# A graph kernel: 56 of 160 edge columns placed by one-hot matmuls, and a count loop unrolled with all its copies on ACT

## The chip, the core and the metric

The kernel runs on one core of a Trainium2 chip. The core has five engines with a queue of instructions each: PE (TensorE, matmuls), DVE (VectorE), ACT (ScalarE), POOL (GpSimd) and SP (which only issues DMAs here). They wait for one another by semaphores. SBUF and PSUM are on-chip memories of 128 partitions; PSUM has eight banks, and matmuls write there. The metric is the device time of one execution in microseconds (us).

## The reference

The program is two layers over one graph with 1250 nodes and 20000 edges, sorted by destination. Each layer is a graph attention network and a mixture of experts, both added to the node features `x` (1250 x 512). What the change touches serves the attention of the first layer and the edge counts of the second:

```python
edge_index = jnp.stack([src, dst])
x = x + _L0_gnn_ref(_layernorm(x), edge_attr_2, ..., edge_index)      # 3 rounds over the edges
x = x + _L0_ffn_ref(_layernorm(x)[None], ...)[0]                       # 8 experts, 2 for each token
x = x + _L1_gnn_ref(_layernorm(x), edge_index, ...)                    # 2 rounds, 4 heads
x = x + _L1_ffn_ref(_layernorm(x)[None], ...)[0]
# in _L0_gnn_ref, for each of 3 rounds:
cnt = segment_sum(ones, dst);  mean_ea = segment_sum(edge_attr, dst) / maximum(cnt, 1)[:, None]
m = leaky_relu(xl[src2] + xr[dst2] + ea2 @ We[k], 0.2);  logit = m @ att[k]
out = segment_sum(xl[src2] * segment_softmax(logit, dst2)[:, None], dst2)
```

Every edge has a record of four numbers: the source node, the destination node, and two edge attributes.

## The kernel before

Nodes lie in 10 tiles of 128. Edges are put in order of destination tile: 88 "supers" of 256 slots each, every super with edges of one node tile, in all 176 tiles of 128 slots. The input lies as 125 partitions x 160 columns (`EP`, `EK`). DVE computes for every edge its slot number (the routing, L1314 to L1362) and builds a record of four numbers (`r_rec`).

**The scatters.** POOL writes the records to their slots in DRAM, one column of 125 edges with each indirect DMA (`scatter`, L624 to L640): 160 of them, in groups of eight between two buffers, each group behind two small copies and a wait for the group of the same buffer before it. The DRAM table is cleared first, with -1 as destination of unused slots. SP waits for all of them (L482) and reads the table back as `slots`, 128 partitions x 176 tiles x 4 numbers. In POOL's queue the addition of the output bias (L709, ten instructions) stands behind the scatters.

**Beside them** DVE, PE and ACT do the layer norm and the two projections of the first round (`xl`, `xr`). DVE then waits for `slots` (L1506), clears the table `ep`, fills it with the edge attributes split into three bf16 parts (`attr_parts`, L1872: three casts for each part, to three columns) and starts the count loop.

**The count loop** (22 steps of 8 tiles, in two half-steps of two supers) makes three things for all rounds: the transposed one-hots of the destinations (`Oht`), the transposed attributes, and the counts of edges for each pair of source and destination node, 1280 columns wide. For a half-step DVE builds one-hots of four tiles over the destinations (`ohr`, L1526) and, for each of two supers, two one-hots over the 1280 sources (`soh`, L1534). PE transposes the former (L1064), sums attributes (L1068), and multiplies one-hot by one-hot into count banks: half 0 in banks 4 and 5, half 1 in banks 6 and 7, eight matmuls for a super (L1080). There is one set of count banks, and the counts run on through the whole loop, so each super's banks are copied out to the table `running` (at a place that a register load from `nidx` gives) before the next super's matmuls touch them. A half-step has four such copies: ACT does three (`keep_running`, L822), behind its three copies of the transposed tables (L834 to L836), and DVE the fourth (L1521): super 1, half 1. In DVE's queue that copy stands between the next half-step's `ohr` and its `soh`. PE waits for `soh` (L1073) and for the copy of the same half (L1075). DVE may overwrite a `soh` pair when PE counts up `s_cs`.

The loops on PE, ACT and DVE are hardware loops over 22 steps, with addresses in registers. Behind the loop DVE sums up the attributes of the self-loops, and the first round over the edges starts: gathers by POOL, matmuls by PE and vector work by DVE, written out without loops.

Of the kernel before, what the change touches and what calls it, by code (L numbers as in the profile page):

```python
# [13 lines left out]
P = 128  # L14
N, E, D = 1250, 20000, 512
NT = -(-N // P)
# [5 lines left out]
TILES = 2 * NSUP  # L22
COLS = TILES + NT
UN = 8
STEPS = TILES // UN
# [104 lines left out]
def build(nc, a, out):  # L130
    ctx = ExitStack()
    with ctx:
# [74 lines left out]
        r_gf, r_pos, r_row = carve(ROf, EK), carve(ROf, EK), carve(ROf, EK)  # L207
        r_posi, r_rowi = carve(ROf, EK).bitcast(I32), carve(ROf, EK).bitcast(I32)
        r_reset, r_oh, r_inc, r_t = (carve(ROf, GE) for _ in range(4))
        r_rec = carve(ROf, 4 * EK)  # L210
        r_pad = carve(ROf, 4 * TILES)
# [125 lines left out]
        s_soh = sem("s_soh")  # L337
        s_cs = sem("s_cs")
        s_cm = [sem("s_cm0"), sem("s_cm1")]
# [38 lines left out]
        s_idx = sem("s_idx")  # L378
        s_pass = sem("s_pass")
        s_pool = sem("s_pool")  # L380
        s_g = [sem(f"s_g{q}") for q in range(SLOTS)]
# [70 lines left out]
        def _(sp):  # L452
# [18 lines left out]
            for k in range(3):  # L471
# [148 lines left out]
        def _(pool):  # L620

            pool.wait_ge(s_route, 1)
            pool.wait_ge(s_padst, 16)
            def scatter(i, again):  # L624
                for h in range(2):
# [3 lines left out]
                    pool.tensor_copy(sci[0:EP, 8 * h:8 * h + 8], r_rowi[0:EP, bass.ds(i * 16 + 8 * h, 8)]).then_inc(s_sccopy, 1)  # L629
                    pool.tensor_copy(scr[0:EP, 32 * h:32 * h + 32], r_rec[0:EP, bass.ds(i * 64 + 32 * h, 32)]).then_inc(s_sccopy, 1)  # L630
# [7 lines left out]
            scatter(0, False)  # L638
            with pool.Fori(1, EK // 16) as i:
                scatter(i, True)  # L640

# [110 lines left out]
        def _(act):  # L752
# [178 lines left out]
        def _(pe):  # L931
# [103 lines left out]
            for k in range(3):  # L1035
# [11 lines left out]
                if k == 0:  # L1047

                    pe.wait_ge(s_ev, NT)
                    pe.sem_inc(s_btc, 2)  # L1050
                    pe.sem_inc(s_bt, 2)
                    pe.sem_inc(s_cs, 2)
# [212 lines left out]
        def _(dve):  # L1265
# [222 lines left out]
            for k in range(3):  # L1488
# [15 lines left out]
                if k == 0:  # L1504

                    dve.wait_ge(s_slots, 16)  # L1506
                    dve.wait_ge(s_proj, NT)
                    do(v.memset(ep, 0.0))
                    settle()
                    do(v.memset(ep[:, :, 18], 1.0))  # L1510
                    attr_parts(v, do, settle, ep, slots[:, 0:TILES, :], Lal[:, 0:TILES])
                    settle()
# [3 lines left out]

                    def keep_running(i, s):

                        n = dve.value_load(nidx[0:1, bass.ds(i * 4 + s, 1)], min_val=0, max_val=NT - 1)
                        dve.wait_ge(s_cm[1], i * 4 + s + 1)  # L1520
                        v.tensor_copy(running[:, bass.ds(n * NP + HALF, HALF)], PS[:, 3072:3072 + HALF]).then_inc(s_cev[1], 1)  # L1521

                    def one_hots(i, first):
                        for h in range(2):
# [12 lines left out]
                    one_hots(0, True)  # L1537
                    with dve.Fori(1, STEPS) as i:
                        one_hots(i, False)
                    keep_running(STEPS - 1, 3)  # L1540
                    for half in range(2):
# [332 lines left out]
def attr_parts(v, do, settle, to, slots, rest):  # L1874

    for c in range(2):
        src = slots[:, :, 2 + c]
        for a in range(3):
            cols = [to[:, :, c * 9 + a * 3 + b] for b in range(3)]
            for col in cols:  # L1880
                do(v.tensor_copy(col, src))
            settle()
            if a < 2:
                do(v.tensor_tensor(rest, src, cols[0], ALU.subtract))
                settle()
                src = rest
# [41 lines left out]
```

## Time and profile before

| | |
|---|---|
| three runs | 4032.01, 4037.03, 4037.14 us (median 4037.03) |
| profiled execution | 4032.53 us, of which the span of its instructions is 4030.7 us |
| busy | PE 3145.7 us (78%), DVE 2256.1 (56%), ACT 1046.9 (26%), POOL 973.5 (24%) |
| granted TensorE clock, mean | 0.907 |

A row of the timeline gives the start (us from the span's start), the length, the engine, the line of the kernel, the operation, output <- inputs, shapes, and how many like instructions are merged in the row; in brackets, how long the engine was idle before it and what released it. Two instructions of one engine overlap a little: the next starts before the one before has written its last result.

### The profile page before, as it was taken

Reading aid. Unit: us, or ns where it says so; the run is one execution under the profiler, and the core shown is the slowest. Engines: PE = TensorE matmul, PEld = TensorE weight load, DVE = VectorE, ACT = ScalarE, POOL = GpSimd, SP = SyncE. Lnnn points to the kernel's source line nnn. Section 1 sums busy time; section 2 is a strip of 40 time slices with the busy share of each in tenths; the row PEclk is TensorE's granted clock in tenths of the full one; section 3 lists DMA queues with packets and bytes.
Section 4 is the critical chain, followed back from the end, with each engine's and each line's share of the span. In section 5 each row is a group of like instructions: output and inputs, shape, how many; then the busy total and the mean of one; then the engine's idle time right before and its main releaser. Section 6 shows DMA issues by size and latency. Waiting matters only on the chain.

```text
span 4030.7 us, 44017 instructions
## 1 busy us (share of the span) xinstructions
PE 3145.7 (78%) x12459; PEld 1772.3 (44%) x12583; DVE 2256.1 (56%) x5144; ACT 1046.9 (26%) x2453; POOL 973.5 (24%) x1360
## 2 busy tenths in 40 slices
PE   5205659996799967999639999978199965997998
PEld 2102325664356643566424444434066424654444
DVE  5207679997799976999820000015666246643233
ACT  0004524443034430344301111103166104640000
POOL 5770016661266612566220000010000000000000
PEclk9658979998899988999859999988599987997999
DMA  3010025442244422444358888851300111000000
GB/s 77 2 16 19 0 77 139 133 131 63 71 127 131 135 70 65 125 133 132 79 192 310 302 312 316 303 211 56 153 1 1 49 47 53 1 29 24 21 31 36
DMA packets 145470, 420.52 MB, mean 104 GB/s; under 512 B 19361, under 2 KB 24200, under 8 KB 144521
## 3 DMA queue, kind: packets, MB, share of 16 engines
q1 hardware_dynamic: 93385, 262.69, 17.8%
q0 software_dynamic: 51760, 152.37, 14.4%
q10 hardware_dynamic: 144, 3.28, 0.2%
q8 instruction: 85, 1.39, 0.1%
q14 instruction: 96, 0.79, 0.1%
HBM read 387.91 MB, written 30.19 MB: 104 GB/s over the span
## 4 chain that ended last, share of the span: by engine, by line
PE 40%; DVE 10%; issue 5%; ACT 3%; DMA 1%; POOL 1%; DVEq 0%; POOLq 0%; SPq 0%; PEldq 0%; ACTq 0%
PE PS L1136 9%; PE PS L1215 6%; PE PS L1152 5%; PE PS L1007 4%; PE PS L1252 3%; PE PS L1259 3%; DVE RO L1766 3%; PE PS L973 3%; ACT RB L922 2%; PE PS L1225 2%; DVE RB L1791 1%; DVE RO L1753 1%; DVE RO L1785 1%; PE PS L974 1%; PE PS L1110 1%
## 5 line engine op out<-in xcount | busy, mean ns | idle before, releaser
L698 POOL DMA_INDIRECT XRT<-xl_d,idxr x423 | 415.6, 982 | 181.4 <-issue 116.4
L1215 PE MATMUL PS<-RA,RB 128*128 128x257 f32 x1600 | 401.0, 396 | 60.4 <-DVE RB L1791 56.9
L973 PE MATMUL PS<-XRT,RO 128*128 x1518 | 419.7, 383 | 25.4 <-DVE RW L1432 9.8
L1007 PE MATMUL PS<-XRT,RW 128*128 128x257 f32 x1692 | 411.6, 384 | 22.1 <-DVE RA L1469 19.4
L1215 PEld LDWEIGHTS PS<-RA,RB 128*128 128x128 f32 x1600 | 289.1, 191 | 172.1 <-DVE RB L1791 100.1
L1007 PEld LDWEIGHTS PS<-XRT,RW 128*128 128x128 f32 x1692 | 314.5, 190 | 88.3 <-issue 17.2
L1435 DVE SCALAR_TENSOR_TENSOR RW<-RW,RB 128x512 f32<-128x512 f32 x528 | 342.3, 685 | 0.0
L1432 DVE TENSOR_TENSOR RW<-PS,XRT 128x512 f32<-128x512 f32 x423 | 281.2, 686 | 12.8 <-PE PS L974 0.5
L1710 DVE TENSOR_TENSOR RA<-XRT,PS 128x512 f32<-128x512 f32 x54 | 37.1, 687 | 415.4 <-ACT XRT L859 415.4
L1469 DVE SCALAR_TENSOR_TENSOR RA<-RA,first,PS 128x514 f32 x264 | 197.3, 747 | 63.8 <-PE PS L1007 63.6
L807 ACT ACTIVATE RW<-RW 128x128 f32<-128x128 f32 x528 | 228.1, 478 | 0.3
L973 PEld LDWEIGHTS PS<-XRT,RO 128*128 128x128 bf16 x1584 | 144.1, 98 | 182.8 <-issue 21.4
L1187 PE MATMUL PS<-RW,XRT 128*128 128x512 f32 x480 | 208.0, 592 | 1.6 <-ACT XRT L769 1.6
L1044 PE MATMUL PS<-RW,XRT 128*128 128x512 f32 x480 | 207.2, 594 | 0.0
L634 POOL DMA_INDIRECT slots_d<-RO x160 | 191.5, 1197 | 61.0 <-issue 43.7
L974 PE MATMUL PS<-RW 128*128 128x512 bf16 x528 | 201.4, 381 | 0.1
L1136 PE MATMUL PS<-RW,XRT 128*128 128x512 f32 x448 | 199.6, 599 | 0.7 <-ACT XRT L853 0.7
L922 ACT ACTIVATE RB<-XRT,al 128x384 f32<-128x384 f32 (+1 forms) x240 | 156.0, 650 | 151.2 <-PE PS L1215 151.2
L1152 PE MATMUL PS<-XRT 128*128 128x512 f32 x432 | 190.0, 592 | 0.7 <-ACT XRT L864 0.7
L801 ACT ACTIVATE RW<-cf,slots 128x128 f32<-128x128 f32 x528 | 181.9, 391 | 18.3 <-PE PS L1007 8.8
L947 PE MATMUL PS<-cf,RA 128*128 128x128 f32 x240 | 53.1, 384 | 167.5 <-DVE RA L1289 119.1
L1136 PE MATMUL PS<-RA,XRT 128*128 128x512 f32 x416 | 182.9, 593 | 0.7 <-ACT XRT L853 0.7
(312 smaller groups left out, 4555.6 us busy)
## 6 DMA issues: line engine op xcount, KB each, us to landing
XRT<-in_L_ffn_w_down SPq DMA_DIRECT2D x27, 2048.0 KB, 12.0
RW<-in_L_ffn_w_gate SPq DMA_DIRECT2D x14, 2048.0 KB, 8.6
RW<-in_L_ffn_w_up SPq DMA_DIRECT2D x14, 2048.0 KB, 13.3
RA<-in_L_ffn_w_gate SPq DMA_DIRECT2D x13, 2048.0 KB, 8.7
RA<-in_L_ffn_w_up SPq DMA_DIRECT2D x13, 2048.0 KB, 13.4
XRT<-m_d SPq DMA_DIRECT2D x16, 640.0 KB, 9.0
RW<-in_L_ffn_W SPq DMA_DIRECT2D x16, 512.0 KB, 4.7
xl_d<-RA SPq DMA_DIRECT2D x6, 1290.0 KB, 6.1
```

The source lines that it names most:

```text
L698: pool.indirect_dma_start(ring[u % (2 * SLOTS)], None, table, bass.IndirectOffsetOnAxis(ap=index, axis=0)).then_inc(s_g[c % SLOTS], 16)
L807: last = act.activation(wring[:, t % 4, :], wring[:, t % 4, :], ACT.Relu, scale=Wn[:, span(i, 2 * SLOTS, t, 1)], bias=Wt[:, span(i, 2 * SL ...
L922: act.activation(wts[c % 3][:, 0:w], srow[h][:, t0:t0 + w], ACT.Exp, bias=al2[:, 3, h, n:n + 1]).then_inc(s_ee, 1)
L973: mmul(b, onehots(i, t, 1), xr3f[:, bass.ds(n * (3 * D) + part * D, D)], start=(part == 0), stop=False)
L974: mmul(b, eaT[:, span(i, SLOTS * 2 // 4 * P, t // 4 * P, P)], wez[:, t % 4, :], start=False, stop=True).then_inc(s_z, 1)
L1007: last = mmul(bank(5 + half, HS), wring[:, t % 4, :], ring[t % (2 * SLOTS)][:, HS * half:HS * half + HS], start=(j == 0), stop=(j == 1))
L1136: last = mmul(bank(2 * h + side), xgT[:, u, c, :], wt[:, c, 512 * h:512 * h + 512], start=(c == 0), stop=(c == KC - 1))
L1152: last = mmul(bank(7), hidT[:, c, :], wd[u][:, c, :], start=(c == 0), stop=(c == HB0 - 1))
L1187: last = mmul(bank(2 * (n % 2) + side), xTg[:, c, n * P:n * P + P], w[:, c, 512 * side:512 * side + 512], start=(c == 0), stop=(c == kc - 1))
L1215: last = mmul(bank(4 * (g % 2) + j, C + 1), wts[c % 3][:, j * P:j * P + P], hx4[:, s, h, :], start=(s == 0), stop=(s == NT - 1))
L1432: v.tensor_tensor(zr[:, j, :], bank((2 * c + j) % 3), ring[(2 * c + j) % (2 * SLOTS)][:, 0:D], ALU.add).then_inc(s_zd, 1)
L1435: v.scalar_tensor_tensor(zr[:, j, :], zr[:, j, :], 0.0, att, ALU.max, ALU.mult, accum_out=Rt[:, span(i, 2 * SLOTS, 2 * c + j, 1)]).then_in ...
```

## The change

Four edits.

- **Products beside scatters.** The first 56 columns (`BYPE`) are no longer scattered; POOL scatters 104. For each of the 56, DVE makes a one-hot over the position in the tile (`m_pos`, 128 wide) and over the tile number (`hot`, 176 wide), and multiplies the latter by nine numbers of the edge: source / 128, source mod 128, destination + 1, and two attributes in three bf16 parts each. PE multiplies `m_pos` by these nine rows (five matmuls) and sums all 56 columns up in five banks. `m_pos` and `m_tile` have three buffers.
- **Merge.** ACT copies the five banks to SBUF (`m_sum`); DVE puts parts together, and adds them to the slots that were read back.
- **The count loop** is written out for all 22 steps on PE, ACT and DVE. All four copies of a half-step are ACT's. `s_cs` goes; DVE waits for the count matmuls of the super before last instead.
- **`attr_parts`** writes three columns with one cast over 176 x 3 elements.

```diff
+BYPE = 56
+FIELDS = 9
@@ sp
-                        sp.wait_ge(s_scat[h], EK // 2 * 16)
+                        sp.wait_ge(s_scat[h], (EK - BYPE + 8 * (1 - h)) // 16 * 8 * 16)
@@ pool
-            with pool.Fori(1, EK // 16) as i:
-                scatter(i, True)
+            with pool.Fori(1, (EK - BYPE) // 16) as i:
+                scatter(i, True, 2)
+            if (EK - BYPE) % 16:
+                scatter((EK - BYPE) // 16, True, 1)
@@ act
-                    with act.Fori(0, STEPS) as i:
+                    act.wait_ge(s_pp, BYPE)
+                    for f in range(0, FIELDS, 2):
+                        n = min(2, FIELDS - f)
+                        last = act.copy(m_sum[:, f:f + n, :], bank(f // 2, n * TILES).rearrange("p (f t) -> p f t", t=TILES))
+                    last.then_inc(s_pc, 1)
+                    for i in range(STEPS):
...
-                            for q, half in ((0, 0), (0, 1), (1, 0)):
+                            for q, half in ((0, 0), (0, 1), (1, 0), (1, 1)):
                                 keep_running(i, h, q, half)
@@ pe
+                    for c in range(BYPE):
+                        pe.wait_ge(s_pm, 2 * c + 2)
+                        for f in range(0, FIELDS, 2):
+                            n = min(2, FIELDS - f)
+                            last = mmul(bank(f // 2, n * TILES), m_pos[c % 3][0:EP, :], m_tile[c % 3][0:EP, f:f + n, :].rearrange("p f t -> p (f t)"),
+                                        start=(c == 0), stop=(c == BYPE - 1))
+                        last.then_inc(s_pp, 1)
+                    pe.wait_ge(s_pc, 1)
...
-                    with pe.Fori(0, STEPS) as i:
+                    for i in range(STEPS):
...
-                                pe.sem_inc(s_cs, 1)
@@ dve
-                    dve.wait_ge(s_slots, 16)
...
+                    for c in range(BYPE):
+                        if c >= 3:
+                            dve.wait_ge(s_pp, c - 2)
+                        v.tensor_scalar(m_pos[c % 3][rows], m_iota[rows, 0:P], m_val[rows, 9, c:c + 1], None, ALU.is_equal)
+                        hot = m_hot[c % 2][rows]
+                        v.tensor_scalar(hot, m_iota[rows], m_val[rows, 10, c:c + 1], None, ALU.is_equal).then_inc(s_pm, 1)
+                        dve.wait_ge(s_pm, 2 * c + 1)
+                        for f in range(FIELDS):
+                            last = v.tensor_scalar(m_tile[c % 3][rows, f, :], hot, m_val[rows, f, c:c + 1], None, ALU.mult)
+                        last.then_inc(s_pm, 1)
                     dve.wait_ge(s_proj, NT)
                     do(v.memset(ep, 0.0))
...
+                    dve.wait_ge(s_pc, 1)
+                    for c in (3, 6):
+                        do(v.tensor_tensor(m_sum[:, c, :], m_sum[:, c, :], m_sum[:, c + 1, :], ALU.add))
...
+                    dve.wait_ge(s_slots, 16)
...
+                    for to, c in ((1, 2), (2, 3), (3, 6)):
+                        do(v.tensor_tensor(slots[:, 0:TILES, to], slots[:, 0:TILES, to], m_sum[:, c, :], ALU.add))
...
-                            if not (first and h == 0):
-                                keep_running(i, 2 * h - 1)
                             for q in range(2):
-                                dve.wait_ge(s_cs, i * 4 + 2 * h + q + 1)
+                                if i * 4 + 2 * h + q >= 2:
+                                    dve.wait_ge(s_cm[1], i * 4 + 2 * h + q - 1)
@@ attr_parts
-            cols = [to[:, :, c * 9 + a * 3 + b] for b in range(3)]
-            for col in cols:
-                do(v.tensor_copy(col, src))
+            at = c * 9 + a * 3
+            do(v.tensor_copy(to[:, :, at:at + 3], src.unsqueeze(2).to_broadcast([P, src.shape[1], 3])))
```

The order of the instructions shows it in three places. On DVE, behind the first round's projections (L1298 and L1300 split `xr`), before:

```order
L1298 CAST XRT<-PS 128x512
L1300 TENSOR_TENSOR XRT<-PS,XRT 128x512
L1508 MEMSET RW 128x2816
L1510 MEMSET RW 128x176
L1881 CAST RW<-slots 128x176 x3
L1884 TENSOR_TENSOR Lal<-slots,RW 128x176
```

and now, the last two of 56 columns and the merge (lines are those of the changed file; L1562 is `m_pos`, L1564 `hot`, L1567 the nine products):

```order
L1567 TENSOR_SCALAR RO<-RO 125x176 x9
L1562 TENSOR_SCALAR RO<-RO 125x128
L1564 TENSOR_SCALAR RO<-RO 125x176
L1567 TENSOR_SCALAR RO<-RO 125x176 x9
L1570 MEMSET RW 128x2816
L1572 MEMSET RW 128x176
L1575 TENSOR_TENSOR RO<-RO 128x176 x2
L1576 SCALAR_TENSOR_TENSOR RO<-RO 128x176
L1579 TENSOR_TENSOR RO<-RO 128x176 x2
L1581 CAST RO<-slots 128x176
L1583 TENSOR_TENSOR RO<-RO 128x176
L1585 TENSOR_TENSOR slots<-slots,RO 128x176 x3
```

Between the projections and the clearing of `ep`, where DVE had only a wait, stand 25 small instructions and 56 x 11 for the products.

On ACT, from the second copy of a half-step to the next half-step's table copies, before (L822 is the copy, L820 the register load ahead of it, L834 the first table copy):

```order
L822 COPY XRT<-PS 128x640
L820 ISA
L820 TENSOR_LOAD nidx
L820 ISA x2
L821 REGISTER_ALU
L822 ISA
L822 COPY XRT<-PS 128x640
L831 REGISTER_ALU
L834 ISA
L834 COPY RO<-PS 128x512
```

and now (L839 is the copy, L837 the load, L856 to L858 the table copies):

```order
L839 COPY XRT<-PS 128x640
L837 TENSOR_LOAD nidx
L837 ISA x2
L839 ISA
L839 COPY XRT<-PS 128x640
L837 TENSOR_LOAD nidx
L837 ISA x2
L839 ISA
L839 COPY XRT<-PS 128x640
L856 COPY RO<-PS 128x512
L857 COPY RW<-PS 128x128
L858 COPY XRT<-PS 128x64
```

A fourth copy with its load stands ahead of the table copies.

On DVE, one half-step of the count loop, before (L1526 and L1528 fill `ohr`, L1521 is the copy, L1534 the one-hots over the sources):

```order
L1526 TENSOR_TENSOR RW<-cf,slots 128x512
L1528 ISA
L1528 COPY RW<-RW 128x128
L1519 ISA
L1519 TENSOR_LOAD nidx
L1519 ISA x2
L1521 ISA
L1521 COPY XRT<-PS 128x640
L1532 REGISTER_ALU
L1534 REGISTER_ALU
L1534 TENSOR_SCALAR RW<-RB,Lal 128x1280
```

and now (L1598, L1600 and L1605):

```order
L1598 TENSOR_TENSOR RW<-cf,slots 128x512
L1600 COPY RW<-RW 128x128
L1605 TENSOR_SCALAR RW<-RB,Lal 128x1280
L1605 TENSOR_SCALAR XRT<-RB,Lal 128x1280
L1605 TENSOR_SCALAR RW<-RB,Lal 128x1280 x2
```

The copy and its load are gone from between `ohr` and the one-hots over the sources.

## Rows read from the trace of the kernel before

**Rows 1.** Two stretches: busy us (count) of PE, PEld, DVE, ACT, POOL; clock; DMA share, GB/s.
```profile
125.00:300.00 175.00, 0.63 (x2) 0.00 (x0) 4.68 (x8) 0.00 (x0) 134.98 (x136) 0.51 0.09 5
318.00:545.00 227.00, 142.04 (x1082) 78.12 (x1104) 149.11 (x310) 128.34 (x264) 0.00 (x0) 0.94 0.00 0
```

**Rows 2.** Waits summed, 318 to 545 us: who waited, for whom; us, times, longest.
```profile
DVE XRT L1521 <- PE PS L1080: 77.8, 44, 4.0
PE PS L1080 <- DVE XRT L1534: 63.8, 43, 1.6
```

**Rows 3.** Timeline of DVE from the projections' end to the first one-hot.
```profile
129.94 0.69 DVE L1300 TENSOR_TENSOR XRT<-PS,XRT 128x512 bf16<-128x512 f32 x1
...
300.85 2.40 DVE L1508 MEMSET RW<- 128x2816 uint32 x1 [170.22 <-DMA slots<-slots_d]
303.78 4.39 DVE L1881 CAST RW<-slots 128x176 bf16<-128x176 f32 x1 [0.53 <-issue]
...
309.05 0.47 DVE L1884 TENSOR_TENSOR Lal<-slots,RW 128x176 f32<-128x176 f32 x1
309.55 1.32 DVE L1881 CAST RW<-Lal 128x176 bf16<-128x176 f32 x3
...
318.30 0.69 DVE L1526 TENSOR_TENSOR RW<-cf,slots 128x512 bf16<-128x512 f32 x1
```

**Rows 4.** Timeline of POOL: first and last of 160 scatters, and the bias additions.
```profile
36.92 1.38 POOL L634 DMA_INDIRECT slots_d<-RO  x1 [1.04 <-issue]
...
294.23 1.18 POOL L634 DMA_INDIRECT slots_d<-RO  x1 [0.30 <-issue]
295.52 12.23 POOL L709 TENSOR_TENSOR RA<-RA,RB 128x512 f32<-128x512 f32 x10
```

**Rows 5.** Timeline: a layer norm's DVE work beside a scatter, and without POOL.
```profile
47.80 5.00 DVE L1289 TENSOR_SCALAR RA<-XRT,mv,rstd 128x512 f32<-128x512 f32 x10
...
50.11 1.55 POOL L634 DMA_INDIRECT slots_d<-RO  x1 [0.91 <-POOL RO L630]
...
2028.25 4.65 DVE L1289 TENSOR_SCALAR RA<-XRT,mv,rstd 128x512 f32<-128x512 f32 x10
```

**Rows 6.** DVE with a scalar per partition: groups (busy us, mean ns) and timeline.
```profile
L1534 DVE TENSOR_SCALAR RW<-RB,Lal 128x1280 bf16<-128x1280 f16 x132 | 68.4, 546 | 0.0
L1578 DVE TENSOR_SCALAR RW<-RW,cf 128x512 bf16<-128x512 bf16 x12 | 3.4, 349 | 0.1
...
540.66 1.01 DVE L1534 TENSOR_SCALAR RW<-RB,Lal 128x1280 bf16<-128x1280 f16 x2
568.40 1.14 DVE L1578 TENSOR_SCALAR RW<-RW,cf 128x512 bf16<-128x512 bf16 x4
```

**Rows 7.** Timeline of the count loop: ACT's start, one half-step, the last copy.
```profile
321.99 0.59 ACT L834 COPY RO<-PS 128x512 bf16 x1 [264.40 <-PE PS L1068]
...
396.18 0.59 ACT L834 COPY RO<-PS 128x512 bf16 x1 [0.35 <-PE PS L1068]
...
396.82 0.23 ACT L836 COPY XRT<-PS 128x64 f32 x1
...
398.41 1.35 ACT L822 CAST XRT<-PS 128x640 f32 x2 [1.37 <-PE PS L1080]
...
399.25 1.28 PE L1080 MATMUL PS<-RW 128*128 128x512 bf16 x8 [0.42 <-ACT XRT L822]
...
400.08 0.69 ACT L822 CAST XRT<-PS 128x640 f32 x1 [0.32 <-PE PS L1080]
...
543.93 0.82 DVE L1521 CAST XRT<-PS 128x640 f32 x1 [2.26 <-PE PS L1080]
```

**Rows 8.** Timeline of PE in a dip of the clock, the same matmuls and transposes.
```profile
409.13 2.29 PE L1080 MATMUL PS<-RW 128*128 128x512 bf16 x8 [0.42 <-ACT XRT L822]
...
411.21 0.74 PE L1064 MATMUL PS<-cb,RW 128*128 128x128 bf16 x5
```

**Rows 9.** A stretch of the first round, columns as in rows 1.
```profile
650.00:700.00 50.00, 49.64 (x260) 31.20 (x263) 47.32 (x117) 20.82 (x67) 31.93 (x49) 1.00 0.49 130
```

More of the change, by code:

```diff
@@ L208, in build @@
         r_posi, r_rowi = carve(ROf, EK).bitcast(I32), carve(ROf, EK).bitcast(I32)
+        at_free = at[0]
         r_reset, r_oh, r_inc, r_t = (carve(ROf, GE) for _ in range(4))
+        at_end = at[0]
+        at[0] = at_free
+        m_val = carve(ROf, (FIELDS + 2) * BYPE).rearrange("p (f k) -> p f k", k=BYPE)
+        m_iota = carve(ROf, TILES // 2).bitcast(BF16)
+        m_pos = [carve(ROf, P // 2).bitcast(BF16) for _ in range(3)]
+        m_tile = [carve(ROf, FIELDS * TILES // 2).bitcast(BF16).rearrange("p (f t) -> p f t", t=TILES) for _ in range(3)]
+        m_hot = [carve(ROf, TILES // 2).bitcast(BF16) for _ in range(2)]
+        m_sum = carve(ROf, FIELDS * TILES).rearrange("p (f t) -> p f t", t=TILES)
+        assert at[0] <= at_end
+        at[0] = at_end
         r_rec = carve(ROf, 4 * EK)
@@ L337, in build @@
         s_soh = sem("s_soh")
-        s_cs = sem("s_cs")
         s_cm = [sem("s_cm0"), sem("s_cm1")]
@@ L379, in build @@
         s_pass = sem("s_pass")
+        s_pm = sem("s_pm")
+        s_pp = sem("s_pp")
+        s_pc = sem("s_pc")
         s_pool = sem("s_pool")
@@ L623, in _, with scatter @@
             pool.wait_ge(s_padst, 16)
-            def scatter(i, again):
-                for h in range(2):
+            def scatter(i, again, halves):
+                for h in range(halves):
                     if again:
@@ L628, in scatter @@
                     pool.sem_inc(s_pass, 1)
[L629 to L630 removed]
+                    pool.tensor_copy(sci[0:EP, 8 * h:8 * h + 8], r_rowi[0:EP, bass.ds(i * 16 + (8 * h + BYPE), 8)]).then_inc(s_sccopy, 1)
+                    pool.tensor_copy(scr[0:EP, 32 * h:32 * h + 32], r_rec[0:EP, bass.ds(i * 64 + (32 * h + 4 * BYPE), 32)]).then_inc(s_sccopy, 1)
                     pool.wait_ge(s_sccopy, i * 4 + 2 * h + 2)
@@ L636, in scatter @@
                             scr[0:EP, 32 * h + 4 * j:32 * h + 4 * j + 4], None).then_inc(s_scat[h], 16)
-            scatter(0, False)
-            with pool.Fori(1, EK // 16) as i:
-                scatter(i, True)
+            scatter(0, False, 2)
+            with pool.Fori(1, (EK - BYPE) // 16) as i:
+                scatter(i, True, 2)
+            if (EK - BYPE) % 16:
+                scatter((EK - BYPE) // 16, True, 1)
             F = Steps(pool, s_pool)
@@ L1504, in _ @@
                 if k == 0:
-                    dve.wait_ge(s_slots, 16)
+                    mine = slice(0, BYPE)
+                    val = lambda f: m_val[rows, f, :]
+                    rec3 = r_rec.rearrange("p (k c) -> p k c", c=4)
+                    do(v.tensor_copy(m_iota[:, 0:P], iota))
+                    do(v.tensor_scalar(m_iota[:, P:TILES], iota[:, 0:TILES - P], float(P), None, ALU.add))
+                    do(v.tensor_copy(val(9), r_li[rows, mine]))
+                    do(v.tensor_copy(val(10), r_gi[rows, mine]))
+                    do(v.tensor_scalar(r_dst[rows, mine], r_src[rows, mine], 7, None, ALU.arith_shift_right))
+                    do(v.tensor_scalar(r_posi[rows, mine], r_src[rows, mine], 127, None, ALU.bitwise_and))
+                    do(v.tensor_scalar(val(2), rec3[rows, mine, 1], 1.0, None, ALU.add))
+                    settle()
+                    do(v.tensor_copy(val(0), r_dst[rows, mine]))
+                    do(v.tensor_copy(val(1), r_posi[rows, mine]))
+                    part, left = m_pos[0][rows, 0:BYPE], r_pos[rows, mine]
+                    for c in range(2):
+                        src = rec3[rows, mine, 2 + c]
+                        for a3 in range(3):
+                            settle()
+                            do(v.tensor_copy(part, src))
+                            settle()
+                            do(v.tensor_copy(val(3 + 3 * c + a3), part))
+                            if a3 < 2:
+                                do(v.tensor_tensor(left, src, part, ALU.subtract))
+                                src = left
+                    settle()
+                    for c in range(BYPE):
[8 more added lines that the diff above has]
+                        last.then_inc(s_pm, 1)
                     dve.wait_ge(s_proj, NT)
@@ L1510, in _ @@
                     do(v.memset(ep[:, :, 18], 1.0))
+                    dve.wait_ge(s_pc, 1)
+                    for c in (3, 6):
+                        do(v.tensor_tensor(m_sum[:, c, :], m_sum[:, c, :], m_sum[:, c + 1, :], ALU.add))
+                    do(v.scalar_tensor_tensor(m_sum[:, 0, :], m_sum[:, 0, :], float(P), m_sum[:, 1, :], ALU.mult, ALU.add))
+                    settle()
+                    for c in (3, 6):
+                        do(v.tensor_tensor(m_sum[:, c, :], m_sum[:, c, :], m_sum[:, c + 2, :], ALU.add))
+                    dve.wait_ge(s_slots, 16)
+                    do(v.tensor_copy(m_sum[:, 1, :], slots[:, 0:TILES, 0].bitcast(I32)))
+                    settle()
+                    do(v.tensor_tensor(m_sum[:, 0, :], m_sum[:, 0, :], m_sum[:, 1, :], ALU.add))
+                    for to, c in ((1, 2), (2, 3), (3, 6)):
+                        do(v.tensor_tensor(slots[:, 0:TILES, to], slots[:, 0:TILES, to], m_sum[:, c, :], ALU.add))
+                    settle()
+                    do(v.tensor_copy(slots[:, 0:TILES, 0].bitcast(I32), m_sum[:, 0, :]))
+                    settle()
                     attr_parts(v, do, settle, ep, slots[:, 0:TILES, :], Lal[:, 0:TILES])
@@ L1515, in _, with one_hots @@
                     dve.wait_ge(s_iota, 16)
[L1517 to L1523, printed above, removed]
+                    def one_hots(i):
                         for h in range(2):
@@ L1535, in one_hots @@
                                 last.then_inc(s_soh, 1)
[L1537 to L1540, printed above, removed]
+                    for i in range(STEPS):
+                        one_hots(i)
                     for half in range(2):
@@ L1878, in attr_parts @@
         for a in range(3):
-            cols = [to[:, :, c * 9 + a * 3 + b] for b in range(3)]
-            for col in cols:
-                do(v.tensor_copy(col, src))
+            at = c * 9 + a * 3
+            do(v.tensor_copy(to[:, :, at:at + 3], src.unsqueeze(2).to_broadcast([P, src.shape[1], 3])))
             settle()
             if a < 2:
-                do(v.tensor_tensor(rest, src, cols[0], ALU.subtract))
+                do(v.tensor_tensor(rest, src, to[:, :, at], ALU.subtract))
                 settle()
```

1 line of the change is left out of this document (removed).

## The prediction

> **What bounds the kernel now.** The busy time by stretches comes first. Between 125 and 300 us PE works 0.63 us and DVE 4.68 us, while POOL is busy 134.98 us [rows 1]: the reader is to see a core that waits for one engine. In the count loop that follows, 318 to 545 us, no engine is full: of 227 us PE is busy 142, DVE 149, ACT 128 [rows 1]. The sum of the waits says what turns there: DVE's copy of a count bank waits 77.8 us for PE, and PE waits 63.8 us for DVE's one-hots [rows 2]. That is a ring of latencies, so what counts is how long one turn of it takes.
>
> The timeline then gives the ends of the first stretch. DVE finishes the projections at 129.94 + 0.69 = 130.6 us, and its next instruction starts at 300.85, after 170.22 us of waiting for the DMA that reads the slots back [rows 3]. POOL's 160 scatters run from 36.92 to 294.23 + 1.18 = 295.4 us: 258.5 us, 1.616 us each [rows 4]. The first one-hot of the count loop starts at 318.30 [rows 3]; the loop's last copy ends at 543.93 + 0.82 = 544.75 [rows 7].
>
> **Scatters.** 56 of 160 columns leave POOL, so 104 remain: 104 x 1.616 = 168 us, an end at 205 us if nothing disturbs them.
>
> **What DVE takes on.** Some 25 small instructions prepare the values; at 0.2 us each, between nothing and the 0.47 us of a subtraction over 176 elements [rows 3], this is 5 us (0 to 12), and the product loop begins at 135.6. For each column DVE issues one comparison over 128 elements, one over 176, waits for the second, and issues nine multiplications over 176. Four such multiplications of 512 bf16 elements with a scalar per partition took 1.14 us and one alone lasts 349 ns, so one starts (1140 - 349) / 3 = 264 ns after the other; of the one-hots over 1280 elements two took 1.01 us and one lasts 546 ns, so 464 ns [rows 6]. The line through both is 130 ns plus 0.26 ns an element: 164 ns at 128 and 176 ns at 176. The awaited comparison costs its whole duration, 349 - 336 x 0.26 = 262 ns, and about 40 to start the next. One column: 0.164 + 0.30 + 9 x 0.176 = 2.05 us. 56 columns: 115 us, an end at 250.4 us undisturbed. PE's five matmuls of a column cover 1584 columns; at the count loop's 1.28 us for eight matmuls of 2560 columns [rows 7] that is 0.8 us, and 1.4 us at the rate of the dip (2.29 us for the same eight [rows 8]): under 2.05 us at either clock level, so PE hides behind DVE and its three buffers never run out.
>
> **The two disturb each other.** When DVE ran ten SBUF-to-SBUF instructions beside the scatters, the scatter took 1.55 us where it otherwise takes 1.18; the ten took 5.00 us, and 4.65 us later on without POOL [rows 4, 5]. I read +0.34 us for a scatter and about 0.17 us of DVE time for each scatter (0.35 us over two). By 135.6 us 61 scatters are out; 43 meet the product loop: 43 x 0.34 = 15 us, so POOL's scatters end at 220, and DVE loses 43 x 0.17 = 7 us. Then POOL runs the ten additions of the output bias, 12.23 us, which stand behind the scatters in its queue. In the run before they hit a DVE cast, which lasted 4.39 us and was over only with the additions [rows 3, 4]; now they fall into the product loop, and I charge all 12 us. Product loop's end: 250.4 + 7 + 12 = 270 us. Bounds: 250 (no disturbance) and, for POOL held off altogether, the first rival.
>
> The Trainium skill speaks against this change (SBUF — State Buffer, section "SBUF: two separate sides"): while DVE runs an instruction in a mode that uses both ports, GpSimd is locked out of the shared pair and cannot write descriptors; it gives about 620 ns alone and 3100 ns beside such a copy. By that factor of five a scatter would take some 6 us, an estimate from that page, 18 of the 43 would get out during the loop, the rest after it, and the count loop would start near 313 us. The row shows 1.55 against 1.18 us, far less, and I go by the row [rows 4, 5].
>
> **From the products to the first one-hot.** Before, 300.85 to 318.30 us = 17.45 us [rows 3]. Out of it go the clearing of the table (now beside PE's last matmuls and ACT's copies; 303.78 - 300.85 = 2.9 us), the 3.9 us in which the cast was held (4.39 against 0.44, a third of the 1.32 us that three take), and six groups of three strided casts at 1.32 us that become six casts of 528 elements. Such a cast is not in the trace: between 0.44 us and the 1.32 us of three [rows 3]; I take 0.75, as its three elements lie together: -3.4 us. In come PE's last column and the hop, 1.0 us; ACT's five copies out of PSUM, 0.4 us each, between its 0.59 us for 512 and 0.23 us for 64 elements [rows 7], 2.0 us; and nine additions and copies over 176 columns at the subtraction's 0.46 us, 4.1 us [rows 3]. The slots, read back by about 226 us, are there. 17.45 - 2.9 - 3.9 - 3.4 + 3.0 + 4.1 = 14.4 us. First one-hot: 270 + 14.4 = 284.4 instead of 318.3: **34 us gained**, bounds -24 (first rival) to +54.
>
> **The count loop.** It has 44 half-steps: 226.5 us, of which 3.7 pass before ACT's first copy at 321.99 [rows 7], 5.06 us each. What goes is DVE's turn: a copy of 0.82 us, behind which the two pairs of one-hots stood in DVE's queue, behind which PE stood. DVE keeps one-hot building (0.69 us for the four tables [rows 3], a small copy, and two pairs of 1.01 us: some 2.9 us a half-step), and runs one pair ahead, so it leaves the ring. ACT gets the fourth copy. What is late next is the ring of ACT and PE over one count bank: copy 0.69 us; 0.15 us to PE (398.41 + 0.69 to 399.25); 0.83 us until ACT may start (399.25 to 400.08): 1.67 us a turn [rows 7]. A half-step has two turns. Between its own two pairs of copies it is that ring, 1.67 us. From the second pair on it is ACT's queue: two copies 1.31 us (1.35 us for two, the next can start a little sooner) and the three table copies (396.18 to 396.82 + 0.23, 0.87 us), 2.18 us, while PE transposes and counts beside them. The register load ahead of each copy is in the 1.35 us for two, which had one between them. Together 3.85 us; 44 x 3.85 + 3.7 = 173 us, a gain of 53. The dips of the clock cost about 1 us each (2.29 against 1.28 us [rows 7, 8]); with seven or eight dips as now I keep back 3 us: **50 us gained**. Bounds: nothing (third rival) and 57. The branch instructions that go lie beside other engines' waits; I count them at nothing, below 0.3 us a step at most.
>
> **Sum.** Span 4030.7 us, profiled execution 4032.5 us. 34 + 50 = 84 us; all that follows waits for the end of the loop in the same order, so it moves with it. 4032.5 - 84 = 3948.5; the median of the runs before, 4037.0, lies 4.5 us above the profiled one, and between the two I say **3950 us**. Its own range is 3920 to 3980.
>
> **Rivals.**
> 1. POOL is held off as long as DVE multiplies. For it: the cast that waited for a whole series of POOL's [rows 3]. Against it: scatters of 1.55 us beside ten DVE instructions in a row [rows 5]. 43 scatters would run after 250.4: 320 us; bias additions until 332; casts after that: one-hots at about 342, a loss of 24. Total -24 + 50: 4006 us.
> 2. The change doesn't get the fast product that I read: one element a cycle, four times 0.26 ns. Then 56 x (0.264 + 0.44 + 9 x 0.315) = 198 us, products end at 334 without port trouble, one-hots at 348: -30 + 50, 4012 us. Against it: the same operation in rows 6.
> 3. PE stays at the lower clock level (1.2 GHz) in the count loop after 160 us of thin work. Eight matmuls in 2.29 us, twice, and 0.74 us of transposes [rows 8]: 5.3 us a half-step, no gain there: 3998 us. Against it: a granted clock of 0.94 in a loop now as thin [rows 1]; the stretch before it was at 0.51.
> 4. Slower than before: the straight-line loop starves for instructions. Place: PE and ACT in the 44 half-steps. Price: DVE once stood 0.53 us on nothing shown (303.25 to 303.78, "issue" [rows 3]); with five such gaps a half-step 44 x 5 x 0.53 = 117 us, 4032.5 - 84 + 117 = 4066 us; it decides from four a half-step on (93 us). Against it: straight-line matmuls keep PE busy 49.64 of 50 us with 260 of them and 263 weight loads [rows 9].
>
> **Chances.** Forecast 0.69; first rival 0.12, second 0.06, third 0.08, fourth 0.05. What a measurement can tell from no change is about 0.2%, 8 us. Rivals 1 to 3 are faster by more; I leave 0.02 for two of them together, which lands within 8 us. Faster 0.93, same 0.02, slower 0.05. The range for 8 in 10, 3915 to 4007, takes in the undisturbed case (20 us below the forecast), third and first rival.
>
> **What would show it.** After: scatters near 1.5 us during the products and the last one at 210 to 225 us; nine multiplications 0.18 us apart, a column in 2.1 us; first one-hot at 280 to 290; one-hots 3.8 to 4.0 us apart, PE waiting for ACT and no longer for DVE. A scatter of over 3 us, a product of 0.3 us, or half-steps of 5 us would each make the sum wrong at its own place; a later stage that grows would make it wrong elsewhere.

## The result, and the profile after

The changed kernel takes 3939.64 us, the median of 4 runs (3938.9 to 3940.32), against 4035.4 us (4032.01 to 4037.14) of 4 runs of the kernel before beside it: a ratio of 0.9764 [0.9747, 0.9781], 96 us less. The span fell from 4030.7 to 3936.9 us. Three marks of the timelines split these 93.8 us: the first one-hot came at 283.46 instead of 318.30 us (34.8 us), the count loop lasts 168.5 instead of 226.5 us (58.0), and what follows it, 3484.9 instead of 3486.0 us, gave 1.0.

The busy time by stretches, in the columns of [rows 1]: the products, the first microseconds of the count loop and the rest of the loop.

```profile
125.00:270.00 145.00, 82.57 (x276) 32.10 (x275) 142.11 (x649) 0.00 (x0) 73.88 (x72) 0.51 0.11 25
283.00:292.00 9.00, 7.68 (x39) 3.68 (x40) 5.38 (x14) 3.55 (x7) 0.00 (x0) 0.51 0.00 0
292.00:452.00 160.00, 124.59 (x1066) 68.18 (x1064) 114.71 (x253) 142.86 (x302) 0.00 (x0) 1.00 0.01 1
```

Where POOL worked alone, DVE is now full: 142 of 145 us. In the loop ACT is the fullest engine, 143 of 160 us, and the granted clock is 1.00.

The timeline of POOL: its last scatter, and the additions of the output bias that stand behind it.

```profile
204.08 1.19 POOL L649 DMA_INDIRECT slots_d<-RO  x1 [0.30 <-issue]
205.38 12.21 POOL L726 TENSOR_TENSOR RA<-RA,RB 128x512 f32<-128x512 f32 x10
```

The scatters end at 205.3 us, as if nothing ran beside them. The timeline of DVE, from the first small instruction behind the projections over a few columns to the first one-hot:

```profile
130.07 0.23 DVE L1537 CAST RO<-cf 128x128 bf16<-128x128 f32 x1
...
135.23 0.66 DVE L1562 TENSOR_SCALAR RO<-RO 125x128 bf16<-125x128 bf16 x1
...
135.97 1.81 DVE L1567 TENSOR_SCALAR RO<-RO 125x176 bf16<-125x176 bf16 x9
...
204.54 14.52 DVE L1567 TENSOR_SCALAR RO<-RO 125x176 bf16<-125x176 bf16 x9
...
219.44 1.66 DVE L1567 TENSOR_SCALAR RO<-RO 125x176 bf16<-125x176 bf16 x9
...
268.34 1.67 DVE L1567 TENSOR_SCALAR RO<-RO 125x176 bf16<-125x176 bf16 x9
270.54 2.40 DVE L1570 MEMSET RW<- 128x2816 uint32 x1 [0.53 <-issue]
273.47 0.53 DVE L1575 TENSOR_TENSOR RO<-RO 128x176 f32<-128x176 f32 x1 [0.53 <-ACT RO L849]
...
277.24 0.56 DVE L1949 CAST RW<-slots 128x528 bf16<-128x528 f32 x1
...
283.46 0.69 DVE L1598 TENSOR_TENSOR RW<-cf,slots 128x512 bf16<-128x512 f32 x1
```

Preparing the values took 5.2 us (130.07 to 135.23). 30 columns start between 135.97 and 204.54, 2.29 us each, beside the scatters; 24 between 219.44 and 268.34, 2.04 us each, with POOL idle. The one between them, 14.90 us from 204.54 to 219.44, is the one that meets the bias additions. With 40 columns, all of them beside scatters (the run bype40 below), a column takes (225.3 - 135.8) / 39 = 2.29 us again.

The waits of the count loop (who waited, for whom; us, times, longest), against [rows 2]:

```profile
PEld PS L1109 <- issue: 46.9, 50, 1.1
DVE RW L1605 <- PE PS L1109: 45.1, 47, 2.3
PE PS L1109 <- ACT XRT L839: 32.0, 44, 0.7
ACT XRT L839 <- PE PS L1109: 17.7, 47, 0.4
```

PE no longer waits for DVE but for ACT; DVE's wait is that for a free one-hot buffer, since it runs ahead. The first row, weight loads that waited for nothing shown, is taken up with the experiments. The timeline of ACT over a half-step, against [rows 7]:

```profile
380.10 1.35 ACT L839 CAST XRT<-PS 128x640 f32 x2 [0.38 <-PE PS L1109]
381.35 0.59 ACT L856 COPY RO<-PS 128x512 bf16<-128x512 bf16 x1
...
381.98 0.24 ACT L858 COPY XRT<-PS 128x64 f32<-128x64 f32 x1
382.09 1.33 ACT L839 CAST XRT<-PS 128x640 f32 x2
383.80 1.34 ACT L839 CAST XRT<-PS 128x640 f32 x2 [0.38 <-PE PS L1109]
...
450.62 1.34 ACT L839 CAST XRT<-PS 128x640 f32 x2 [0.38 <-PE PS L1109]
```

From 380.10 to 382.09 us ACT is never idle: its queue (work that stands back to back on one engine), 1.99 us. From 382.09 to 383.80, 1.71 us, its second pair must wait until PE has counted on the banks: the ring (a turn of copy, hop to PE, count and hop back). Together 3.70 us, where it was 5.06. The loop ends with the last copy at 450.62 + 1.34 = 451.96.

### The profile page after: what moved, and what is told of

It is laid out like the page before. It is cut to its first block, busy times and chain, and to the rows that moved or that the text cites. A ratio compares the mean times of both kernels' runs of the same rounds, so it can differ in the third digit from the quotient of the medians.

```text
span 3936.9 us, 43910 instructions
## 1 busy us (share of the span) xinstructions
PE 3231.0 (82%) x12863; PEld 1799.0 (46%) x12863; DVE 2359.3 (60%) x5727; ACT 1066.8 (27%) x2501; POOL 903.6 (23%) x1290
## 3 DMA queue, kind: packets, MB, share of 16 engines
q0 software_dynamic: 49968, 152.19, 14.4%
## 4 chain that ended last, share of the span: by engine, by line
PE 41%; DVE 10%; issue 5%; ACT 2%; DMA 1%; POOL 1%; DVEq 0%; POOLq 0%; SPq 0%; PEldq 0%; ACTq 0%
PE PS L1164 9%; PE PS L1243 6%; PE PS L1180 5%; PE PS L1029 4%; PE PS L1280 4%; PE PS L1287 4%; DVE RO L1835 3%; PE PS L995 3%; ACT RB L944 2%; PE PS L1253 2%; DVE RB L1860 1%; DVE RO L1822 1%; DVE RO L1854 1%; PE PS L996 1%; PE PS L1138 1%
## 5 line engine op out<-in xcount | busy, mean ns | idle before, releaser
L995 PE MATMUL PS<-XRT,RO 128*128 x1584 | 432.4, 382 | 22.2 <-DVE RW L1460 10.8
L881 ACT ACTIVATE XRT<-PS 128x512 f32<-128x512 f32 x54 | 32.3, 597 | 508.9 <-PE PS L1164 508.9
```

The lines of the kernel that those rows point to most:

```text
L995: mmul(b, onehots(i, t, 1), xr3f[:, bass.ds(n * (3 * D) + part * D, D)], start=(part == 0), stop=False)
```

## The experiments

Each edit is shown against the changed kernel, but for the first. For the loops the table gives the time from the first to the last of the 44 comparisons that fill `ohr`, one for each half-step, divided by 43; before it was (536.6 - 318.3) / 43 = 5.08, after it is (444.6 - 283.5) / 43 = 3.75.

| kernel | us | ratio to before | first one-hot | a half-step |
|---|---|---|---|---|
| the loop alone | 3975.52 | 0.9843 [0.9826, 0.9859] | 318.2 | 3.72 |
| the products alone | 4002.21 | 0.9908 [0.9891, 0.9924] | 284.7 | 5.14 |
| straight line, copy on DVE | 4001.81 | 0.9908 [0.9892, 0.9925] | 283.5 | 5.15 |
| loops, all copies on ACT | 3948.58 | 0.9777 [0.9761, 0.9793] | 283.5 | 3.91 |
| the change | 3939.64 | 0.9764 [0.9747, 0.9781] | 283.5 | 3.75 |
| bias additions spread | 3928.66 | 0.9731 [0.9715, 0.9747] | 270.8 | 3.74 |
| 40 columns | 3909.46 | 0.9683 [0.9667, 0.9699] | 252.8 | 3.73 |
| tables between the pairs | 3929.26 | 0.9731 [0.9715, 0.9748] | 285.2 | 3.47 |
| all three | 3888.23 | 0.9635 [0.9619, 0.9651] | 243.9 | 3.47 |

**Each half of the change by itself.** The kernel before with the new loop:

```diff
-                    with act.Fori(0, STEPS) as i:
+                    for i in range(STEPS):
...
-                            for q, half in ((0, 0), (0, 1), (1, 0)):
+                            for q, half in ((0, 0), (0, 1), (1, 0), (1, 1)):
...
-                                dve.wait_ge(s_cs, i * 4 + 2 * h + q + 1)
+                                if i * 4 + 2 * h + q >= 2:
+                                    dve.wait_ge(s_cm[1], i * 4 + 2 * h + q - 1)
```

> The kernel before with only the count loop changed: written out, all four copies of a half-step on ACT; all 160 columns scattered. My theory, two gains that add and don't touch: the loop gives all of its 58 us here too, half-steps of 3.70 us, 4035 - 58 = 3977 us (3973 to 3981). Rival, the loop is fast only because PE multiplies before it and the clock rises sooner: half-steps of 4 us and more, over 3988 us.

The changed kernel with the old loop:

```diff
-                    for i in range(STEPS):
+                    with act.Fori(0, STEPS) as i:
...
-                            for q, half in ((0, 0), (0, 1), (1, 0), (1, 1)):
+                            for q, half in ((0, 0), (0, 1), (1, 0)):
```

PE's and DVE's parts go back in the same way.

> The changed kernel with the count loop of before (hardware loops, DVE makes the fourth copy). My theory: first one-hot at 283.5 us as in the changed kernel, half-steps of 5.06 us as before: 3940 + 58 = 3998 us (3994 to 4002). Rival of the loop_alone run (the clock's history): half-steps under 4.8 us here, below 3988 us.

The loop alone took 63.2 us off its kernel before (4038.7 us), the products alone 36.5. The groups of those 44 comparisons in the two kernels (ns min/median/max, first to last start):

```profile
L1517 DVE TENSOR_TENSOR RW<-cf,slots x44: 682/684/694, 318.2 to 478.1; 128x512 bf16<-128x512 f32 x44
```

```profile
L1607 DVE TENSOR_TENSOR RW<-cf,slots x44: 680/684/691, 284.7 to 505.6; 128x512 bf16<-128x512 f32 x44
```

The first leaves the start where it was and shortens the loop, the second the reverse. Their sum, 99.7 us, is the 96 of the whole within the scatter of the runs, so the halves add up. Half-steps of 3.72 us without products before the loop also rule out the rival that the loop is fast only through PE's work ahead of it. The products alone came out 0.2 us above the range expected. They hold the merge and the one cast of `attr_parts` too, which no run took alone; by the traces six casts of 0.55 to 0.71 us stand where six groups of three took about 1.32 each, the hold left aside: some 4 us.

**The copy's engine, or the branches?** The new loop has two main edits in one, and a small one: the semaphore by which DVE learns that a one-hot buffer is free (`s_cs` before). The straight-line code with the fourth copy on DVE and the new semaphore:

```diff
-                            for q, half in ((0, 0), (0, 1), (1, 0), (1, 1)):
+                            for q, half in ((0, 0), (0, 1), (1, 0)):
...
+                            if i or h:
+                                keep_running(i, 2 * h - 1)
```

> The changed kernel, its count loop written out, but the fourth copy of a half-step back on DVE, ahead of the one-hots over the sources. My theory, the copy in DVE's queue made the ring long: half-steps of 4.9 to 5.1 us, 3940 + 53 to 61 = 3993 to 4001 us. Rival, the hardware loops' branches and address arithmetic cost the time: half-steps near 3.8 us, under 3950 us.

And the hardware loops with all copies on ACT, also with the new semaphore:

```diff
-                    for i in range(STEPS):
+                    with act.Fori(0, STEPS) as i:
...
-                    for i in range(STEPS):
+                    with pe.Fori(0, STEPS) as i:
...
-                    for i in range(STEPS):
-                        one_hots(i)
+                    one_hots(0, True)
+                    with dve.Fori(1, STEPS) as i:
+                        one_hots(i, False)
```

> The changed kernel with hardware loops on PE, ACT and DVE again, and all four copies on ACT. My theory: half-steps of 3.7 to 3.9 us, branches cost at most 0.3 us a step of two, so 3940 to 3950 us. Rival, the branches: 4.5 us and more a half-step, above 3975 us.

Without branches but with the copy on DVE nothing is gained over the products alone, 4001.81 against 4002.21 us (0.8 above the range expected), and the old pair of waits is back:

```profile
DVE XRT L1599 <- PE PS L1109: 77.1, 42, 4.6
...
PE PS L1109 <- DVE XRT L1613: 69.3, 42, 1.8
```

With branches and all copies on ACT nearly all is gained: 3948.58. The copy's engine is worth 62.2 us in the straight line (4001.81 - 3939.64), where nothing else differs, and 53.6 in the loops (4002.21 - 3948.58), where the semaphore changes with it. With the copies on ACT the straight line is worth 8.9 us by the medians, whose intervals of the ratio overlap, and 43 x (3.91 - 3.75) = 6.9 by the loops in the traces. Whether the copy could have stayed on DVE, behind the one-hots instead of ahead of them, was not run. Where the 6.9 us lie, ACT's timeline of the looped kernel shows over the two half-steps of a step, and one of its waits:

```profile
376.73 1.35 ACT L839 CAST XRT<-PS 128x640 f32 x2 [0.30 <-PE PS L1109]
...
378.87 1.34 ACT L839 CAST XRT<-PS 128x640 f32 x2
380.54 1.35 ACT L839 CAST XRT<-PS 128x640 f32 x2 [0.33 <-PE PS L1109]
...
382.42 0.24 ACT L858 COPY XRT<-PS 128x64 f32 x1
382.81 1.36 ACT L839 CAST XRT<-PS 128x640 f32 x2
384.47 1.36 ACT L839 CAST XRT<-PS 128x640 f32 x2 [0.30 <-PE PS L1109]
```

```profile
PEld PS L1109 <- issue: 49.1, 51, 1.2
```

Its queue takes 2.14 us in one half-step (376.73 to 378.87) and 2.27 in the next (380.54 to 382.81), instead of 1.99; its ring takes 1.67 and 1.66 instead of 1.71. Before the later pair ACT stands 0.15 us behind the last table copy (382.42 + 0.24 = 382.66, against 382.81); in the straight line the next copy starts 0.13 us before that one's end (381.98 + 0.24 = 382.22, against 382.09). The weight loads' time on nothing shown, 49.1 us here and 46.9 in the straight line, is no cost of the layout.

**POOL's additions beside DVE.** One addition for every four half-steps of the loop, instead of ten in a row during the products:

```diff
                     pool.wait_ge(s_tpc, NT * k + n + 1)
+                    if k == 0:
+                        pool.wait_ge(s_bt, 4 * n + 5)
                     pool.tensor_tensor(hin[:, n, :], hin[:, n, :], bout, ALU.add).then_inc(s_bo, 1)
```

> The changed kernel, with POOL's ten bias additions of the first round held back until the count loop, one every four half-steps. My theory, they hold DVE's products for the 12.8 us that one column lost, and DVE has about 1 us to spare in each half-step of the loop: first one-hot near 270.7 us, loop longer by 0 to 3 us, 3940 - 12.8 + 0 to 3 = 3927 to 3930 us. Rival, the hold only moves into the loop, whose one-hots are of the same kind of instruction: 3938 to 3942 us.

The column that had been held is an ordinary one, by DVE's timeline, and an addition in the loop takes POOL 1.27 us and holds DVE's two one-hots over the sources, 2.10 us where such a pair took 1.01 [rows 6]:

```profile
204.59 1.82 DVE L1569 TENSOR_SCALAR RO<-RO 125x176 bf16<-125x176 bf16 x9
...
257.89 2.40 DVE L1572 MEMSET RW<- 128x2816 uint32 x1 [0.54 <-issue]
```

```profile
296.95 2.10 DVE L1607 TENSOR_SCALAR RW<-RB,Lal 128x1280 bf16<-128x1280 f16 x2 [0.98 <-PE PS L1111]
```

```profile
297.43 1.27 POOL L728 TENSOR_TENSOR RA<-RA,RB 128x512 f32<-128x512 f32 x1 [13.46 <-PE PS L1099]
```

The table's clearing starts 12.65 us sooner (270.54 - 257.89), and the loop is no slower (3.74 us a half-step), so DVE had that time to spare: 11 us less in all, by the medians of two sets of runs and by the trace.

**Fewer columns.** The scatters had ended 65 us before the products; 16 columns go back to POOL:

```diff
-BYPE = 56
+BYPE = 40
```

> The changed kernel with 40 columns by products and 120 scattered. My theory, DVE's products set the start of the loop and POOL has 52 us to spare: products end near 227 us, scatters near 231, the bias additions then hold DVE's casts until 243.5, first one-hot near 252 us, a gain of 31: 3909 us (3905 to 3914). Rival, scatters and additions now stand in a row behind which the whole merge waits: one-hot at 263 us, 3920 us.

```profile
229.61 1.19 POOL L649 DMA_INDIRECT slots_d<-RO  x1 [0.30 <-issue]
230.91 12.22 POOL L726 TENSOR_TENSOR RA<-RA,RB 128x512 f32<-128x512 f32 x10
```

```profile
228.39 2.40 DVE L1570 MEMSET RW<- 128x2816 uint32 x1 [0.54 <-issue]
231.32 12.01 DVE L1575 TENSOR_TENSOR RO<-RO 128x176 f32<-128x176 f32 x1 [0.53 <-ACT RO L849]
...
252.79 0.69 DVE L1598 TENSOR_TENSOR RW<-cf,slots 128x512 bf16<-128x512 f32 x1
```

Scatters and products now end within 3 us of each other. The ten additions hold another instruction, an addition of 176 columns that took 0.53 us in the changed kernel: here 12.01.

**Why were the scatters not slowed?** Either DVE's instructions were too short to hold POOL up, or what slowed the scatter of [rows 5] was not DVE's work at all. Ahead of the products DVE multiplies by a scalar per partition: 21 times 512 f32 elements, then 20 times 1280 bf16, then 40 times 88 f32; this work is added, and none is left out.

```diff
+                    def probe(rounds, count, w, cast):
+                        at = lambda j: cast(RW[:, 4096 + w * j:4096 + w * j + w])
+                        for _ in range(rounds):
+                            for j in range(count):
+                                do(v.tensor_scalar(at(j + 1), at(0), cf[:, QSEL:QSEL + 1], None, ALU.mult))
+                            settle()
+                    probe(3, 7, 512, lambda r: r)
+                    probe(4, 5, 640, lambda r: r.bitcast(BF16))
+                    probe(1, 40, 88, lambda r: r)
```

> The changed kernel with 81 more DVE instructions ahead of the products, between SBUF and SBUF, on numbers that nothing uses: 21 of 512 f32 elements (about 0.46 us each), 20 of 1280 bf16 (0.46 us), 40 of 88 f32 (0.18 us), back to back beside the scatters; some 28 us more. My theory, a scatter waits for the DVE instruction that is under way, so the length of one counts: scatters of 1.5 us beside the first two kinds, 1.19 us beside the third, as beside the products. Rival, it is the f32 elements, or the two-ported mode as such: beside the bf16 ones 1.19 us, or beside the short ones 1.5 us.

DVE's groups by shape (busy us, mean ns), and POOL's timeline while they ran:

```profile
L1565 DVE TENSOR_SCALAR RW<-RW,cf 128x1280 bf16<-128x1280 bf16 x20 | 10.9, 609 | 0.1
L1565 DVE TENSOR_SCALAR RW<-RW,cf 128x512 f32<-128x512 f32 x21 | 9.3, 513 | 0.1
L1565 DVE TENSOR_SCALAR RW<-RW,cf 128x88 f32<-128x88 f32 x40 | 8.4, 338 | 0.0
```

```profile
144.12 1.45 POOL L649 DMA_INDIRECT slots_d<-RO  x1 [0.30 <-issue]
...
159.68 1.72 POOL L649 DMA_INDIRECT slots_d<-RO  x1 [0.30 <-issue]
...
163.24 1.19 POOL L649 DMA_INDIRECT slots_d<-RO  x1 [0.30 <-issue]
...
167.73 1.19 POOL L649 DMA_INDIRECT slots_d<-RO  x1 [0.30 <-issue]
```

Beside the two long forms a scatter is slowed: to between 1.36 and 1.45 us beside the f32 one (142.45 to 147.54), to between 1.38 and 1.72 beside the bf16 one (150.96 to 159.68). Beside the short one the first takes 1.23 (161.70) and all four after it 1.19, as alone (163.24 to 167.73). The first and the third form differ only in their length, so that decides. The kernel ran once, in 3971.57 us.

**ACT's queue, mended.** If a half-step is ACT's queue plus a ring in which ACT idles, work moved from the one into the other is free. Two of the three table copies go between the pairs:

```diff
-                            act.copy(eaT[:, bass.ds((i * 2 + h) * P, P)], tb[:, 512:640])
-                            act.copy(RT[:, bass.ds((i * 2 + h) * 64 + 1280, 64)], bank(2 + h, 64)).then_inc(s_btc, 1)
                             for q, half in ((0, 0), (0, 1), (1, 0), (1, 1)):
+                                if q == 1 and half == 0:
+                                    act.copy(eaT[:, bass.ds((i * 2 + h) * P, P)], tb[:, 512:640])
+                                    act.copy(RT[:, bass.ds((i * 2 + h) * 64 + 1280, 64)], bank(2 + h, 64)).then_inc(s_btc, 1)
```

> The changed kernel; of ACT's three table copies in a half-step the two small ones stand between the two pairs of count copies, where ACT waits for PE. My theory, a half-step is 1.99 us of ACT's queue and 1.71 us of the ring of one bank, with 0.38 us of idle ACT in the latter: the two copies (0.27 us) go into the idle time, half-steps of 3.45 us, 3940 - 11 = 3929 us (3927 to 3932). Rival, something else sets the turn (PE's order, DVE's one-hots): 3938 to 3942 us.

```profile
379.60 1.31 ACT L839 CAST XRT<-PS 128x640 f32 x2
...
381.29 1.35 ACT L839 CAST XRT<-PS 128x640 f32 x2
...
383.01 1.31 ACT L839 CAST XRT<-PS 128x640 f32 x2
```

The ring, with the two copies now inside it, stays at 1.69 us (379.60 to 381.29), the queue falls to 1.72: 3.41 us, and 10.4 us less in all, although here the loop began 1.7 us later.

**All three together** (40 columns, bias additions spread, tables between the pairs; the diffs are those above):

> Three of the edits together: 40 columns by products, the bias additions one every four half-steps of the count loop, the two small table copies between the pairs of count copies. My theory: products end near 227 us, the last scatter at 231, the slots are back at 236, and with nothing holding DVE the first one-hot is at 245 instead of 252.8; half-steps of 3.43 us. 3909.5 - 8 - 11 = 3890 us (3886 to 3896). Rival, the bias additions cost the shorter half-steps what they didn't cost the longer ones, 10 us or more: 3900 us and above.

3888.23 us (3887.16 to 3889.82; before 4034.33): 51 us below the change. The three gains by themselves, 30.2 + 11.0 + 10.4 = 51.6, add up. The bound has moved back to the scatters: DVE waits again for the slots, briefly, in its timeline.

```profile
235.49 0.32 DVE L1584 CAST RO<-slots 128x176 f32<-128x176 int32 x1 [1.34 <-DMA slots<-slots_d]
...
243.94 0.69 DVE L1601 TENSOR_TENSOR RW<-cf,slots 128x512 bf16<-128x512 f32 x1
```

## Why the prediction was right, and what was mis-sized

Forecast 3950 us, measured 3939.64: inside its own range of 3920 to 3980. By the trace the span was to be 4030.7 - 84 = 3946.7 and is 3936.9. Two of its signs didn't come: scatters near 1.5 us with the last at 210 to 225, and one-hots 3.8 to 4.0 us apart, where 3.75 came.

- **The product loop: right, in each term.** Begin 135.6 forecast and 135.23 found; a column 2.05 and 2.04 us; DVE's loss beside the scatters 7 us and 30 x (2.29 - 2.04) = 7.5; the bias additions 12 and 14.90 - 2.04 = 12.9; end 270 and 270.0. bias_spread confirms the additions' price by taking it away. The rival of one element a cycle fell with the column's 2.04 us, and PE stayed hidden, at the lower clock (0.51).
- **The scatters beside the products: mis-sized, without effect on the sum.** The step "+0.34 us for a scatter" came from ten instructions of 0.5 us (5.00 us for ten [rows 5]); a product is a third of that. Beside products a scatter took 1.18 to 1.27 us, most of them 1.19, and the last ended at 205.3 and not at 220. The sum didn't move, since the products end the stretch. By the prediction's own numbers the slots were ready at 226 us, 44 before the products; in truth POOL was done with its additions at 217.6, 52 before them. That slack is what 40 columns turned into 30 us.
- **The rival in which POOL is held off fell** for the scatters; in the other direction it is true: POOL's additions held a product for 12.9 us. The Trainium skill (SBUF — State Buffer, section "SBUF: two separate sides") says that of a GpSimd instruction and a DVE instruction in a mode that uses both ports, or with two SBUF inputs, the one that starts first gets the shared pair for a whole instruction, and the other blocks fully. The held product and the held addition of 12.01 us agree with it for POOL's arithmetic, but the hold lasted through ten instructions and not one. The factor of five for a scatter was the prediction's own step from the page's two times: the same section ties the wait to the end of the DVE instruction, not to a factor, and the most that a run here shows is 1.72 against 1.19 us.
- **From the products to the first one-hot: right**, 14.4 forecast and 13.5 found (270.0 to 283.46). The casts of 528 elements, which no row of before had, took 0.55 to 0.71 us, where 0.75 was taken.
- **The count loop: the mechanism right, its size 8 us off.** 226.5 - 50 = 176.5 us were forecast, 168.5 came. The ring was put at 1.67 and is 1.71. ACT's queue was put at 2.18 and is 1.99: two copies were taken at 1.31 us, and 1.25 pass until the first table copy starts (380.10 to 381.35); the table copies were taken to the end of the last, and the next pair starts 0.13 us before it. The terms came from the looped kernel, and looped_act_copies indeed shows 2.14 and 2.27, 2.2 in the mean. With the first half-steps at the lower clock the mean from ACT's first copy, at 287.06, on is (451.96 - 287.06) / 44 = 3.75, 0.10 below 3.85: 4.4 us. Another 3 us were kept back for dips of the clock: of the seven or eight it spoke of the loop before had six, the loop after none.
- **Straight-line code: put at nothing, worth about 7 us.** "I count them at nothing, below 0.3 us a step at most" failed as a value, and its bound is just missed too: a step is two half-steps, 2 x (3.91 - 3.75) = 0.32 us. This lies inside the 8 us of the loop. The rival of instruction starvation fell, since with the copies on ACT the straight line has no more "issue" waits than the loops (46.9 and 49.1 us); that of a PE at the lower clock held for the first 9 us of the loop only.

## What to carry to other kernels

Where several engines share a loop, write down one turn of it from the timeline as a queue (instructions back to back on one engine) plus a ring (a latency in which that engine idles): the change is worth what it takes from that sum, and work moved from the queue into the ring is free as long as it fits into the idle time there, as the two small table copies did. When work is split between two engines, size the split by the time at which each side ends, after trying what each does to the other; a third of the edges was too much, a quarter was better; no other split was run. Look at what stands next in the queue of an engine that gets done sooner: POOL's additions came forward and cost 11 us.

## What was not expected of the hardware

- **The clock.** In stretches of 2 us, the loop before shows six dips between 378 and 525 us, in which the granted clock falls to between 0.50 and 0.57 ([rows 8] are from one of them); the loop after shows none once it has reached 1.00. The other runs part by the half-step: the products alone keep the dips at 5.14 us (first row, and its PE below), loops with all copies on ACT at 3.91 us have none (last row).

```profile
295.00:512.00 217.00, 134.09 (x1040) 74.30 (x1060) 142.51 (x296) 124.64 (x254) 0.00 (x0) 0.95 0.00 0
```

```profile
347.42 2.29 PE L1111 MATMUL PS<-RW 128*128 128x512 bf16 x8 [0.42 <-ACT XRT L840]
```

```profile
293.00:458.00 165.00, 124.43 (x1038) 69.98 (x1058) 113.02 (x252) 147.84 (x299) 0.00 (x0) 1.00 0.00 0
```

  PE was busy 134.09 of 217 us in the one and 124.43 of 165 in the other. Why the clock holds in the one and not in the other no run here shows.
- **Who pays for sharing depends on length, and on which engine asks.** A scatter beside DVE instructions of 0.2 us is not slowed, but DVE is: 0.25 us a column beside them (2.29 against 2.04). Ten additions on POOL keep a DVE instruction out until all ten are through, in three places: a product for 12.9 us, an addition for 12.01 us in all, and the cast of [rows 3], which came when 4 us of the ten were left. Not every instruction is held: the clearing of the table took 2.40 us beside them [rows 3] and without them (270.54).
